# Setup merged into the first graph stage, and x, results and output laid 64 rows to a partition

**Profile.** How to read it: one execution, slowest core, us unless ns; L and a number is a source line. 1 busy time by engine, 2 the same in 40 slices (tenths; PEclk the granted TensorE clock), 3 DMA queues, 4 the chain that set the end, 5 groups by cost and what they waited for, 6 DMA issues and landing times. The chain is left out here.

```text
span 1549.5 us, 40252 instructions
## 1 busy us (share of the span) xinstructions
PE 1361.3 (88%) x9480; PEld 1167.9 (75%) x9481; DVE 1106.7 (71%) x4475; ACT 1010.1 (65%) x2903; POOL 557.1 (36%) x869
## 2 busy tenths in 40 slices
PE   2999979999759999999999999969998599999940
PEld 1677769999728887778777788868888499999940
DVE  2999965666479998989898999767777344444435
ACT  0666646666459999999999999835454244444433
POOL 2778731111321121111121100027778355555530
PEclk9999989999869999999999999979999799999985
DMA  8323210000111111010111110043111322222239
GB/s 218 96 94 95 95 32 2 0 0 0 32 42 26 25 33 26 25 26 24 28 36 27 25 25 18 2 143 80 51 50 56 71 71 70 73 69 71 71 88 264
DMA packets 104622, 88.25 MB, mean 57 GB/s; under 512 B 10294, under 2 KB 89014, under 8 KB 104374
## 3 DMA queue, kind: packets, MB, share of 16 engines
q1 hardware_dynamic: 85286, 63.21, 15.1%
q0 software_dynamic: 8704, 17.91, 3.7%
q10 hardware_dynamic: 10512, 5.90, 1.5%
HBM read 56.50 MB, written 24.20 MB: 52 GB/s over the span
## 5 line engine op out<-in xcount | busy, mean ns | idle before, releaser
L890 PE MATMUL c_po<-c_V,c_ET 128*128 128x128 f32 x2048 | 275.2, 277 | 3.9 <-DVE c_z L691 1.3
L795 ACT ACTIVATE c_E<-c_L,c_shift 128x256 f32<-128x256 f32 x512 | 259.5, 517 | 0.0
L890 PEld LDWEIGHTS c_po<-c_V,c_ET 128*128 128x128 f32 x2048 | 248.6, 192 | 12.1 <-DVE c_z L691 6.6
L1571 ACT ACTIVATE e_hT<-e_ph,e_b 128x256 f32<-128x256 f32 x288 | 118.7, 470 | 173.4 <-PE e_ph L1601 172.5
L660 DVE CUSTOM_DVE_ANT_0 c_L<-c_pk,c_mask 128x256 f32<-128x256 f32 x512 | 206.2, 414 | 4.8 <-PE c_pk L848 4.6
L691 DVE SCALAR_TENSOR_TENSOR c_z<-c_po,c_inv,c_z 128x128 f32<-128x128 f32 x448 | 155.3, 347 | 45.9 <-ACT c_E L795 18.2
L667 DVE SCALAR_TENSOR_TENSOR c_L<-c_L 128x512 f32<-128x512 f32 x256 | 170.4, 675 | 2.2 <-PE c_pk L848 1.3
L781 ACT COPY c_ET<-c_pe 128x512 f32<-128x512 f32 x256 | 149.2, 583 | 32.6 <-PE c_pe L104 31.4
L1553 POOL DMA_INDIRECT rows_out<-e_y,e_to x144 | 140.0, 972 | 57.4 <-issue 57.4
L756 POOL TENSOR_TENSOR c_ve<-c_mv,lneps 128x2 f32<-128x2 f32 x32 | 15.9, 498 | 388.6 <-DVE c_mv L717 388.6
L104 PE MATMUL c_pe<-ident,c_E 128*128 128x128 f32 x1024 | 153.6, 273 | 0.0
(11 more groups left out here) (225 smaller groups left out, 2758.2 us busy)
## 6 DMA issues: line engine op xcount, KB each, us to landing
e_xg<-rows_in SPq DMA_DIRECT2D x72, 129.0 KB
a_AT<-in_adjT SPq DMA_DIRECT2D x32, 256.0 KB, 2.7
WC<-in_WrT SPq DMA_DIRECT2D x32, 256.0 KB, 2.8
c_AN<-in_adj SPq DMA_DIRECT2D x32, 256.0 KB, 2.6
f_y<-rows_out SPq DMA_DIRECT2D x16, 512.0 KB, 5.8
X<-in_x SPq DMA_DIRECT2D x8, 512.0 KB, 7.5
out<-X ACTq DMA_DIRECT2D x8, 512.0 KB, 4.7
c_queriesT<-c_qkT SPq DMA_DIRECT2D x32, 96.0 KB
```

The costliest lines, as they stand in the source:

```text
L795: act.activation(E[par(g)][:, t, h, :], L[par(g)][:, t, h, :], ACT.Exp, bias=shift[par(g)][:, n:n + 1], accum_out=total[par(g)][:, n:n + 1 ...
L890: mm = nc.tensor.matmul(p_o[i % 2][:, c:c + D], ET[w % 2][:, (2 * k + m) * P:(2 * k + m + 1) * P], V[par(g)][:, m, n % HEADS, :], start=(m ...
```

**Old kernel.**

| | before |
|---|---|
| time, median of 3 runs | 1547.66 us (1546.37 to 1553.25) |
| profiled execution: its own time, its span | 1551.69 us, 1549.5 us |
| busy PE, DVE, ACT, POOL over the span | 88%, 71%, 65%, 36% |
| DMA moved | 88.25 MB in 104622 packets, 89014 of them of 512 B to 2 KB |

**Task.**

```python
x = x + _L0_gnn_ref(_layernorm(x), adj, ...)   # agg = eps*x + adj@x; silu(rmsnorm(agg@W1 + b1)) @ W2 + b2
x = x + _L0_ffn_ref(_layernorm(x), route_id, ...)  # 2 layers: h = relu(h@(Ws+Wr[e]).T + bs+br[e] + h), e by route_id
x = x + _L1_gnn_ref(_layernorm(x), adj, ...)   # 8-head graph attention on adj, sigmoid
x = x + _L1_ffn_ref(_layernorm(x), ...)        # shared expert + top 2 of 8 experts (gelu), weighted
return x
```

**Patch.** The block `setup` is gone. `gnn0` builds the constants itself, starts with the first eighth of x, and issues the other loads between those of the first eight graphs. VectorE does the steps of the setup in six portions (`first_steps`), one at the end of each of its iterations 1 to 6; GpSimd's sum of routed and shared weights moves one iteration later, and TensorE waits for the weights only ahead of the first hidden product. The host lays x out by partition, 64 rows (32 KB) to each; the target rows of `route`, the reads of `combine` and the output follow the same order, and the host turns the output back.

```diff
 def gnn0(...):
+        xs = X[:, :, :, :].rearrange("p j b (t d) -> p (j b t) d", d=D)
+        def load_x(eng, k):
+            eng.dma_start(xs[:, 8 * k:8 * k + 8, :], d["x"][:, 8 * k:8 * k + 8, :]).then_inc(x_in[min(k, 2)], 16)
...
             def _(sp):
-                load_ffn0(sp, ffn0_weights, ffn0_weights_in, d)
+                load_x(sp, 0)
+                sp.dma_start(eps[:, :], d["a_eps"].partition_broadcast(P)).then_inc(eps_in, 16)
...
                         sp.dma_start(WC[:, par(g), bass.ds(pair(g), 1), :], wr[par(g), :, bass.ds(pair(g), 1), :]).then_inc(wr_in[par(g)], 16)
-
-                sweep(sp, 0, body)
+                        if isinstance(pair(g), int):
+                            if number(g) == 0:
+                                sp.dma_start(WS[:, :, :], d["WsT"]).then_inc(shared_in, 16)
+                            if number(g) == 1:
+                                sp.dma_start(idi[:, :], d["route"]).then_inc(small_in, 16)
+                                sp.dma_start(bs[:, :], d["bsT"]).then_inc(small_in, 16)
+                                sp.dma_start(biases[:, 0:EXPERTS0, :], d["brT"]).then_inc(small_in, 16)
+                            if number(g) < 7:
+                                load_x(sp, number(g) + 1)
+                            else:
+                                load_ffn0(sp, ffn0_weights, ffn0_weights_in, d)
+                sweep(sp, 5, body)
...
             def _(dve):
-                dve.wait_ge(weights_in, 16 * 5)
-                dve.tensor_scalar(rmsw[:, :], rmsw[:, :], 512 ** 0.5, None, ALU.mult).then_inc(rms_weight, 1)
-                dve.wait_ge(rms_weight, 1)
+                dve.wait_ge(ident_ready, 2)
+                dve.wait_ge(eps_in, 16)
+                dve.tensor_scalar(epsi[:, :], ident[:, :], eps[:, 0:1], None, ALU.mult).then_inc(loops_ready, 1)
+                dve.wait_ge(x_in[0], 16)
+                def first_steps(i):
+                    if i == 0:
+                        dve.wait_ge(shared_in, 16)
+                        for l in range(2):
+                            for k in range(2):
+                                w = WS[:, l, k * HID + k * P:k * HID + (k + 1) * P]
+                                dve.tensor_tensor(w, w, ident[:, :], ALU.add).then_inc(shared_ready, 1)
+                    if i == 1:
+                        dve.wait_ge(weights_in, 16 * 5)
+                        dve.tensor_scalar(rmsw[:, :], rmsw[:, :], 512 ** 0.5, None, ALU.mult).then_inc(rms_weight, 1)
+                        dve.wait_ge(rms_weight, 1)
+                    if i == 2:
+                        dve.wait_ge(shared_ready, 4)
+                        for l in range(2):
+                            dve.tensor_copy(WC[:, l, EXPERTS0, :], WS[:, l, :])
+                    if i == 3:
+                        dve.wait_ge(small_in, 16 * 3)
...
                         if isinstance(pair(g), int) and number(g) == 4:
-                            dve.wait_ge(x_rest_in, 16 * 7)
+                            dve.wait_ge(x_in[1], 16)
+                        if isinstance(pair(g), int) and number(g) == 7:
+                            dve.wait_ge(x_in[2], 16 * 6)
...
+                    if (g := at(0)) and isinstance(pair(g), int) and number(g):
+                        first_steps(number(g) - 1)
...
             def _(pool):
...
+                    if g := at(1):
                         pool.wait_ge(wr_in[par(g)], loads(g))
+                        if isinstance(pair(g), int) and number(g) == 0:
+                            pool.wait_ge(shared_ready, 4)
                         w = one(WC[:, par(g), bass.ds(pair(g), 1), :])
                         pool.tensor_tensor(w, w, WS[:, par(g), :], ALU.add).then_inc(wr_sum, 1)
...
             def _(act):
+                load_gnn0(act, gnn0_weights, weights_in, d)
...
             def _(pe):
-                pe.wait_ge(weights_in, 16 * 5)
+                pe.wait_ge(ident_ready, 2)
                 def body(at):
+                    if (g := at(2)) and isinstance(pair(g), int) and number(g) == 0:
+                        pe.wait_ge(weights_in, 16 * 5)
...
 def route(...):
-                    made(pool.iota(target[:, :, :, k * TILES:(k + 1) * TILES], [[NODES, GRAPHS], [P, TILES]], base=k * TOKENS, channel_multiplier=1))
+                    made(pool.iota(target[:, :, :, k * TILES:(k + 1) * TILES], [[TILES, GRAPHS], [1, TILES]], base=k * TOKENS, channel_multiplier=GRAPHS * TILES))
...
 def combine(...):
-        yt = rows_out[0:CHOICES * TOKENS, :].rearrange("(k j v t p) d -> k j v p t d", k=CHOICES, v=2, t=UNIT, p=P)
-        ot = out.rearrange("g n d -> (g n) d").rearrange("(j v t p) d -> j v p t d", v=2, t=UNIT, p=P)
+        yt = rows_out[0:CHOICES * TOKENS, :].rearrange("(k p j v t) d -> k j v p t d", k=CHOICES, v=2, t=UNIT, p=P)
+        ot = out.rearrange("p (j v t) d -> j v p t d", v=2, t=UNIT)
...
 def kernel(**inputs):
-        "x": v["x"],
+        "x": c(v["x"].reshape(GRAPHS * TILES, P, D).transpose(1, 0, 2)),
...
-    out = nc.dram_tensor("out", (GRAPHS, NODES, D), F32, kind="ExternalOutput").ap()
+    out = nc.dram_tensor("out", (P, GRAPHS * TILES, D), F32, kind="ExternalOutput").ap()
...
-    return r.results[0]["out"]
+    return c(r.results[0]["out"].transpose(1, 0, 2)).reshape(GRAPHS, NODES, D)
```

More of the change, by code:

```diff
@@ L133, in load_route, with gnn0 @@
         eng.dma_start(to, of).then_inc(weights_in, 16)
-def gnn0(nc, outer, X, x_rest_in, ident, mhalf, lneps, rmseps, epsi, WC, WS, gnn0_weights, weights_in, ffn0_weights, ffn0_weights_in, d):
+def gnn0(nc, outer, X, ident, mhalf, lneps, rmseps, epsi, WC, WS, biases, ids, gnn0_weights, ffn0_weights, ffn0_weights_in, d):
     with ExitStack() as ctx:
@@ L151, in gnn0 @@
         W1, W2, b1, rmsw, b2 = gnn0_weights
+        eps = sb("a_eps", [P, 1])
+        idi = sb("a_idi", [1, 64], I32)
+        idf = sb("a_idf", [1, 64])
+        ok = sb("a_ok", [1, 64])
+        bs = sb("a_bs", [P, 4])
         AT = two("a_AT", [P, TILES, NODES])
@@ L170, in gnn0 @@
         p_out = bank("a_pout")
+        x_in = [sem(f"a_x_in{k}") for k in range(3)]
+        eps_in, shared_in, small_in = (sem(n) for n in ("a_eps_in", "a_shared_in", "a_small_in"))
+        weights_in = sem("a_weights_in")
+        ident_ready = sem("a_ident")
+        loops_ready = sem("a_loops_ready")
+        shared_ready = sem("a_shared_ready")
+        table = sem("a_table")
         rms_weight = sem("a_rms_weight")
@@ L211, in _, with step @@
+                sweep(sp, 5, body)
             @block.vector
             def _(dve):
-                dve.wait_ge(weights_in, 16 * 5)
-                dve.tensor_scalar(rmsw[:, :], rmsw[:, :], 512 ** 0.5, None, ALU.mult).then_inc(rms_weight, 1)
-                dve.wait_ge(rms_weight, 1)
+                n = 0
+                def step(ins):
+                    nonlocal n
+                    ins.then_inc(table, 1)
+                    n += 1
+                    dve.wait_ge(table, n)
+                dve.wait_ge(ident_ready, 2)
@@ new lines, in _ @@
+                dve.wait_ge(eps_in, 16)
[18 more added lines that the diff above has]
+                        dve.wait_ge(small_in, 16 * 3)
+                        dve.tensor_copy(biases[:, EXPERTS0, :], bs[:, :])
+                        dve.tensor_tensor(biases[:, 0:EXPERTS0, :], biases[:, 0:EXPERTS0, :], bs[:, :].unsqueeze(1).to_broadcast([P, EXPERTS0, 4]), ALU.add)
+                        step(dve.tensor_copy(idf[:, :], idi[:, :]))
+                        step(dve.tensor_scalar(ok[:, :], idf[:, :], 0.0, None, ALU.is_ge))
+                    if i == 4:
+                        step(dve.tensor_scalar(idf[:, :], idf[:, :], float(EXPERTS0), -float(EXPERTS0), ALU.min, ALU.add))
+                        step(dve.tensor_tensor(idf[:, :], idf[:, :], ok[:, :], ALU.mult))
+                    if i == 5:
+                        step(dve.tensor_scalar(idf[:, :], idf[:, :], float(EXPERTS0), None, ALU.add))
+                        step(dve.tensor_copy(ids[:, :, :].rearrange("a j b -> a (j b)"), idf[:, :]))
@@ L259, in _ @@
             def _(pool):
+                pool.memset(ident[:, :], 0.0).then_inc(ident_ready, 1)
+                pool.wait_ge(ident_ready, 1)
+                pool.affine_select(out=ident[:, :], in_=ident[:, :], compare_op=ALU.not_equal, fill=1.0, base=0,
+                                   pattern=[[-1, P]], channel_multiplier=1).then_inc(ident_ready, 1)
+                pool.memset(mhalf[:, :], -0.5).then_inc(ident_ready, 1)
+                pool.memset(lneps[:, :], LN_EPS).then_inc(ident_ready, 1)
+                pool.memset(rmseps[:, :], 512 * RMS_EPS).then_inc(ident_ready, 1)
+                pool.wait_ge(ident_ready, 5)
+                pool.wait_ge(loops_ready, 1)
                 def body(at):
@@ L1678, in _ @@
                 act.wait_ge(stored, 16 * (UNITS))
[L1681 to L1756, removed]
@@ L1768, in program @@
         sem = lambda name: outer.enter_context(nc.semaphore(name))
```

(5 more changed lines are left out.)

**Estimate beforehand.** The prediction took the kernel to wait for transfers at both ends, with VectorE pacing the filled first stage: 1547.7 us less 14 in front and 8 at the end gives 1525.7 us, range 1512 to 1538 us.

**After the run.** The kernel now needs 1.0% less time.

| | before | after |
|---|---|---|
| time, median of 4 runs each | 1548.38 us (1546.37 to 1553.25) | 1533.65 us (1532.61 to 1534.78) |
| profiled execution: its own time, its span | 1551.69 us, 1549.5 us | 1532.61 us, 1530.6 us |
| DMA packets | 104622 | 75950 |

The ratio is 0.990, with a 95% interval of 0.9875 to 0.9926: 14.7 us faster, within an interval from 11.5 to 19.4 us.

The account below looks back on a forecast made before the run.

Parts of the forecast that it names:

- 14 in front: Front of the kernel: 17 us off for the earlier start, less 3 us for VectorE's setup work, net 14 us.
- 8 at the end: Last stage: 4 KB runs spend less DMA time per byte than 512-byte runs, taking 8 us off.
- The second graph can begin near 13 us where it began near 30; I take 17 us off the front: First graph stage: less data ahead of the second graph's adjacency lets that graph start sooner, 17 us off.
- the prediction's sum: Front: about 3.2 MB ahead of the second graph at 301 GB/s, 10.5 us plus start and landing, near 13 us.
- The setup work falls into the filling pipeline; I charge 3 us: First stage: VectorE's 3.83 us of setup work falls into the filling pipeline, which has some slack; 3 us charged.
- A fifth off 48 us would be 9; I take 8: Last stage: 4 KB runs cut transfer time by a fifth, 9 us of 48; 8 us taken.
- 266 against 321 GB/s: Full-share DMA rates behind the last-stage saving: last stage 266, adjacency stretch 321 GB/s, the latter at share 0.28.
- transfers set the pace: Last stage: 12.6 MB go at 263 GB/s while VectorE is busy 22.64 of 36 us, so transfers bound it.
- buffering and VectorE keep part: Last stage: part of the 9 us saving is lost to buffering and VectorE, leaving 8 us.
- The strongest counter-case: Last stage: 128 partitions 32 KB apart collide in memory, half rate, 48 us more, 1580 us; chance of slower 0.03.

**Why the prediction was right in front and too high at the end.**

**The outcome and its main cause.** The prediction took 22 us off (14 in front, 8 at the end) and forecast 1525.7 us; the kernel became 14.7 us faster, 1533.65 us, in the slower part of the range of 1512 to 1538. Nearly all of it is the front, where the first graph stage ends 14.0 us sooner by the profiles, and there the cause is the order of the loads: the first adjacency is asked for at 1.76 us, not at 21.37 us behind all of x. With the setup still merged but all loads of x and of the setup put back ahead of the adjacency, the first hidden product started at 28.1 us, not 16.7, and the kernel took 1545.44 us, only 2.1 us under the kernel before on that chip. Merging the two blocks is not by itself what pays: against the kernel with the setup block kept and the new order in memory (10.9 us under the kernel before on its chip), the merge with the old order of loads brought the first hidden product 0.7 us forward, ended the first stage 3.4 us later, about half of it by a stretch of lower clock, and had a last stage 2.0 us longer; the rest of the gap between the two is not accounted for.

**"The second graph can begin near 13 us where it began near 30; I take 17 us off the front": right in kind, 2 us too much.** The second graph's product starts at 14.86 us, 15.2 us sooner, and the first hidden product, which follows it on TensorE, 15.3 us sooner. GpSimd waited 2.40 us for that adjacency, which lies behind the shared weights and an eighth of x in its queue, as the prediction had it. The wait ended at 13.75 us; the 1.1 us from there to the product, with GpSimd's step on the adjacency in it, are not in the prediction's sum.

**"The setup work falls into the filling pipeline; I charge 3 us": about right.** From the first hidden product to the first output product it took 19.1 us in the changed kernel, and 17.3 us with the old setup block and the new order in memory; both ran at the full granted clock there. That is 1.8 us. From the first to the last output product it took 169.1 us, 1.0 us more than before. Together they are 2.8 us. That VectorE's steps are the reason is not shown: GpSimd's sum of weights also moved, and no run has one without the other. The loads of x between the graphs are hardly it, since with all loads put back ahead the first of the two took 20.6 us, some 1.6 of them by a stretch of lower clock.

**Two parts of the 14.0 us belong to no step of the prediction.** In the kernel before, the granted clock averaged 0.83 from 40 to 50 us (a stretch at the lower of the two levels, 1.2 GHz, after TensorE had been busy 2.97 of the 5 us from 35 to 40); in the changed kernel's profile it stayed at 1.00 from 10 to 60 us, though TensorE was busy only 2.85 of the 5 us from 20 to 25. The changed kernel with eight buffers in its last stage has the same front, and there the clock averaged 0.72 from 25 to 30 us: its first output product started at 37.4 us, not 35.8. So some 1.6 us of the gain by profile is this dip, which came in four of the seven kernels' profiles and not in the other three. And 15.3 - 2.8 + 1.6 gives 14.1: that the front came out at just the 14 us of the prediction is in part luck. The order of x in memory has a share as well: with runs of 512 bytes the merged kernel's first hidden product came at 18.1 us, not 16.7, so 1.4 us of the front are its.

```profile
40.00:50.00 10.00, 8.09 (x25) 4.95 (x26) 7.42 (x20) 7.60 (x17) 7.27 (x13) 0.83 0.29 82
```

```profile
25.00:30.00 5.00, 2.48 (x6) 1.85 (x6) 4.38 (x12) 4.21 (x8) 4.09 (x7) 0.72 0.55 185
```

**"A fifth off 48 us would be 9; I take 8": this step failed, and it is the size of one term.** It also rested on thin rows: 266 against 321 GB/s is 17%, 8 us, and the 321 is scaled up from a stretch at a share of 0.28 that moved packets of 2 KB, not of 4. The DMA time did fall, from 47.2 to 35.8 us of packets' time, by more than the fifth; but the last stage went only from 50.7 to 49.0 us. VectorE does wait for transfers there, as "transfers set the pace" has it, but what held them back was the round trip: with two buffers a read is asked for only when the sum of the unit two back (a unit is an eighth of the rows) is done, so at most two units' reads are under way, and cheaper packets lower DMA's share (0.93 to 0.73) more than the time. With a buffer for each unit and no such wait (the loops written out as well) the stage took 36.8 us and the kernel 1523.51 us; the same with runs of 512 bytes took 44.4 us, where two buffers took 51.6 us, so the wait for buffers held the stage before the change too. The layout is worth nearly the 8 us that the prediction gave it, 7.6, but in a stage that doesn't wait for its buffers. The prediction said that "buffering and VectorE keep part", and took one microsecond off for it.

**How much two buffers let through is not settled.** The stage with the new order in memory and two buffers took 49.0 us in the changed kernel, 45.9 us where the setup block was kept, and 47.9 us with the old order of loads, with the same code in that stage; with the old order in memory 50.7 and 51.6 us. The means, 47.6 and 51.2, differ by 3.6 us. In the traces of the first three the difference lies in VectorE's waits for reads (11.3, 8.5 and 10.7 us after the first unit); why the reads come later is open. This scatter may also be part of why the two halves alone looked larger than the whole: the merge alone gave 10.8 us, the order in memory alone 10.9 us, both together 14.7, each known to some 4 us. Part is an overlap that the traces show: alone, the new order in memory starts the first stage 3.2 us sooner, through an earlier end of the setup block, and on top of the merge 1.4 us.

**The rest is not shown to come from the change.** From the first stage's last output product to the first read of the last stage took 1279.9 us before, 1276.7 us after, and 1276.4 to 1280.4 us in the other five runs. The merge with the old order in memory has both the least and the most of these, so the 3.2 us which the profile of before is longer there are not shown to be an effect of the change.

**The strongest counter-case, rows 32 KB apart colliding in memory at half the rate, did not come.** (By the prediction's own terms it would have given 1582 us, not 1580.) Runs of 4 KB, 32 KB apart, moved at 418 to 421 GB/s in full stretches with eight buffers. The Trainium skill, on the page "DMA: Bandwidth & Descriptors", section "Latency and other measured facts", gives falling rates for row pitches of 512 KiB and more; no run here has such a pitch. The same page of the Trainium skill, in its section "Specifications", puts the least transfer for line rate at 512 B. Here runs of that length did not reach the rate of longer ones: in full stretches of the last stage with eight buffers, runs of 512 bytes moved 290 to 342 GB/s at a DMA share of 1.15 to 1.21, runs of 4 KB 418 to 421 GB/s at 1.03.

**What to carry to other kernels.**

At the start of a kernel list the loads by when their first reader needs them: asking for the first graphs' adjacencies, 256 KB each, ahead of 3.5 MB of x and not behind it brought the first hidden product 11 us forward here, and the removal of the block boundary by itself 0.7 us. Before you credit cheaper transfers to a stage, look for the wait that issues them; where it is a buffer coming free, as here, DMA's share can fall (0.93 to 0.73) and nearly all of the time stay (50.7 to 49.0 us), and the buffers are what to change. Two changes that shorten the same start are not added.

**What the runs showed of the hardware that was not expected.**

- Eight rows to a run of 4 KB instead of eight runs of 512 bytes took about 30% of DMA time per byte away in the last stage with eight buffers (0.87 of 36.8 us against 1.03 of 44.4 us, for the same bytes; in full stretches 1.03 / 420 against 1.16 / 335).
- Issuing seven loads of x (512 KB each) held SyncE's queue for 13.65 us with runs of 512 bytes and for 5.07 us with runs of 4 KB.
- With the same front, the granted clock fell to its lower level for a short stretch in one execution and not in another, and the first stage moved by some 1.6 us (first output product at 35.8 or 37.4 us).
